# One-hots two score groups ahead and a column addition in four pieces, on VectorE, in a graph and attention layer

### Which function is being tuned?

```python
def mix(inputs, ...):
    q = inputs @ Wq + bq
    k = inputs @ Wk + bk
    v = inputs @ Wv + bv
    att = softmax(einsum('bmc,bnc->bmn', q, k), axis=-1)
    att = att / (1e-9 + sum(att, axis=1, keepdims=True))
    out = v * sum(att, axis=1)[..., None]
    out = out @ Wo + bo
    ...
    return relu(out) + inputs

def gcn_conv(x, W, b, src, dst, n_nodes):
    ...
    norm = dinv[s] * dinv[d]
    out = segment_sum(norm[:, None] * (x @ W)[s], d, num_segments=n_nodes)
    return out + b

x = x + gnn(layernorm(x), edges, ...) + mix(layernorm(x), ...)
x = x + ffn_fp8(layernorm(x), W)
```

### What was edited?

The one-hots that VectorE makes stand two groups ahead in place of one. The column addition of the tile before is cut into four pieces of 1024 columns (the last 678), which stand in groups 4 to 7, each ahead of the group's maximum; before, it was one instruction behind the maximum of group 4. The counting of destinations (L994, in the first 16 tiles that have it) moves from behind groups 3 and 6 to behind groups 0 and 2. The lists of one-hots by engine become functions that return the same lists, and the buffer of squares grows to two slots a window, of which one is used.

```diff
--- before.py
+++ after.py
@@ -739,8 +739,15 @@
         at += RING * CHUNKS * CODES // 2
         ctile = regionB[:, at:at + NP].bitcast(F16).rearrange("p (b t n) -> p b t n", b=2, t=T)
         at += NP
-        squares = regionB[:, at:at + P].bitcast(F16).rearrange("p (b n) -> p b n", b=2)
-        ON_ACT, ON_POOL, ON_DVE = (0,), (1, 2), (3,)
+        squares = regionB[:, at:at + 2 * P].bitcast(F16).rearrange("p (b s n) -> p b s n", b=2, s=2)
+        ON_DVE = (3,)
+        LEAD = 2
+
+        def on_act(u):
+            return (0,)
+
+        def on_pool(u):
+            return (1, 2)
 
         def column(table, t, u, q):
 
@@ -866,14 +873,17 @@
                 def source_squares(t, u):
                     n = t * WPT + (u + 1)
                     act.wait_ge(att_low, n)
-                    act.activation(squares[:, u % 2], col16[:, 0:P], ACT.Square, bias=column(low, t, u, ON_ACT[0]),
-                                   scale=-1.0).then_inc(att_square, 1)
+                    for q in on_act(u):
+                        ins = act.activation(squares[:, u % 2, q], col16[:, 0:P], ACT.Square, bias=column(low, t, u, q),
+                                             scale=-1.0)
+                    ins.then_inc(att_square, 1)
 
                 def source_onehots(t, u):
                     n = t * WPT + (u + 1)
                     act.wait_ge(att_square, n)
                     act.wait_ge(att_count, n)
-                    act.activation(lowhot[:, u % RING, ON_ACT[0]], squares[:, u % 2], ACT.Relu, bias=ones[:],
+                    n = len(on_act(u))
+                    act.activation(lowhot[:, u % RING, 0:n], squares[:, u % 2, 0:n], ACT.Relu, bias=ones[:],
                                    scale=-1.0).then_inc(att_low, 1)
 
                 def windows(t, b, between):
@@ -927,7 +937,7 @@
 
                     n = t * WPT + (u + 1)
                     wait_apart(pool, att_count, n, passed)
-                    for q in ON_POOL:
+                    for q in on_pool(u):
                         ins = pool.tensor_scalar(lowhot[:, u % RING, q], col16[:, 0:P], column(low, t, u, q),
                                                  None, ALU.is_equal)
                     ins.then_inc(att_pool, 1)
@@ -991,6 +1001,8 @@
 
                     g, j = divmod(i, WIN)
                     at = slice(g * SUBS, (g + 1) * SUBS)
+                    if i > 0:
+                        dve.wait_ge(att_found, i)
                     dve.tensor_scalar(matches, distance[:, at].rearrange("p r e -> p (r e)"), float(j), None, ALU.is_equal,
                                       ALU.add, accum_out=found[:, g, j:j + 1]).then_inc(att_found, 1)
 
@@ -998,9 +1010,11 @@
 
                     dve.wait_ge(att_acc, t + 1)
                     for g, (a, n) in enumerate(GROUPS):
-                        if g < NG - 1 or t < T - 1:
+                        if g < NG - LEAD or t < T - 1:
                             for v in range(WPG):
-                                code_onehots(t, (g + 1) * WPG + v)
+                                code_onehots(t, (g + LEAD) * WPG + v)
+                        if t > 0 and g >= NG - NQ:
+                            add_columns(t - 1, 1 - b, g - (NG - NQ))
                         dve.wait_ge(att_s, t * NG + (g + 1))
                         dve.tensor_scalar(score[:, b, a:a + n], ps[:, 2 + g % SB, 0:n], 1.0, None, ALU.mult, ALU.max,
                                           accum_out=mx[:, b, g:g + 1]).then_inc(att_sc, 1)
@@ -1016,25 +1030,29 @@
                     dve.tensor_tensor(soft[:, b, 2:3], rowbias[:, one], soft[:, b, 1:2], ALU.subtract
                                       ).then_inc(att_nb, 1)
 
-                def add_columns(t, b):
-                    dve.wait_ge(att_e, t * NQ + NQ)
-                    dve.tensor_reduce(soft[:, b, 3:4], rowsums[:, b], AX.X, ALU.add).then_inc(att_rz, 1)
-                    dve.wait_ge(att_rz, t * 3 + 1)
-                    dve.reciprocal(soft[:, b, 4:5], soft[:, b, 3:4]).then_inc(att_rz, 1)
-                    dve.wait_ge(att_rz, t * 3 + 2)
-                    dve.tensor_tensor(soft[:, b, 4:5], soft[:, b, 4:5], rowmask[:, t:t + 1], ALU.mult
-                                      ).then_inc(att_rz, 1)
-                    dve.wait_ge(att_rz, t * 3 + 3)
-                    dve.wait_ge(att_acc, t + 2)
-                    dve.scalar_tensor_tensor(out=acc, in0=score[:, b], scalar=soft[:, b, 4:5], in1=acc,
-                                             op0=ALU.mult, op1=ALU.add).then_inc(att_acc, 1)
+                def add_columns(t, b, part):
+                    if part == 0:
+                        dve.wait_ge(att_e, t * NQ + NQ)
+                        dve.tensor_reduce(soft[:, b, 3:4], rowsums[:, b], AX.X, ALU.add).then_inc(att_rz, 1)
+                        dve.wait_ge(att_rz, t * 3 + 1)
+                        dve.reciprocal(soft[:, b, 4:5], soft[:, b, 3:4]).then_inc(att_rz, 1)
+                        dve.wait_ge(att_rz, t * 3 + 2)
+                        dve.tensor_tensor(soft[:, b, 4:5], soft[:, b, 4:5], rowmask[:, t:t + 1], ALU.mult
+                                          ).then_inc(att_rz, 1)
+                        dve.wait_ge(att_rz, t * 3 + 3)
+                        dve.wait_ge(att_acc, t + 2)
+                    a, n = PARTS[part]
+                    ins = dve.scalar_tensor_tensor(out=acc[:, a:a + n], in0=score[:, b, a:a + n], scalar=soft[:, b, 4:5],
+                                                   in1=acc[:, a:a + n], op0=ALU.mult, op1=ALU.add)
+                    if part == NQ - 1:
+                        ins.then_inc(att_acc, 1)
 
                 dve.memset(acc, 0.0).then_inc(att_zero, 1)
                 dve.wait_ge(att_zero, 1)
                 dve.sem_inc(att_acc, 2)
                 g_split(0, 0)
                 g_split(1, 1)
-                for u in range(WPG):
+                for u in range(LEAD * WPG):
                     code_onehots(0, u)
                 row_maximum(0, 0, lambda g: None)
                 for t in range(1, T - 1):
@@ -1043,10 +1061,8 @@
                     def midway(g):
                         if g == 1:
                             g_split(t + 1, 1 - b)
-                        if g == NG // 2:
-                            add_columns(t - 1, 1 - b)
-                        if g in (3, 6) and (t - 1) * 2 < QW * WIN:
-                            count_degrees((t - 1) * 2 + (g == 6))
+                        if g in (0, 2) and (t - 1) * 2 < QW * WIN:
+                            count_degrees((t - 1) * 2 + (g == 2))
                     if t == T - 4:
                         dve.wait_ge(att_degout, 32)
                         dve.tensor_scalar(deg[:], deg[:], 1.0, None, ALU.add).then_inc(att_deg, 1)
@@ -1055,13 +1071,14 @@
                         dve.tensor_reduce(missed[:, 0:1], deg[:], AX.X, ALU.add).then_inc(recount_sum, 1)
                     row_maximum(t, b, midway)
                 link = chain(dve, dve_steps)
-                row_maximum(T - 1, 1, lambda g: add_columns(T - 2, 0) if g == NG // 2 else None)
+                row_maximum(T - 1, 1, lambda g: None)
                 dve.wait_ge(dinv_ready, 1)
                 row_factors(link)
                 dve.wait_ge(recount_all, 1)
                 link(dve.tensor_scalar(missed[0:1, 1:2], ps[0:1, 0, 0:1], float(E + NP), None, ALU.not_equal))
                 dve.tensor_copy(recount[0:1], missed[0:1, 1:2]).then_inc(recount_flag, 1)
-                add_columns(T - 1, 1)
+                for part in range(NQ):
+                    add_columns(T - 1, 1, part)
                 link(dve.memset(cs[:], 0.0))
                 last = N - (T - 1) * P
                 for bank in range(-(-T // K)):
```

### Where does the old version spend its time?

How to read it: one execution, slowest core, us unless ns; L and a number is a source line. 1 busy time by engine, 2 the same in 40 slices (tenths; PEclk the granted TensorE clock), 3 DMA queues, 4 the chain that set the end, 5 groups by cost and what they waited for, 6 DMA issues and landing times. The chain is left out here.

```text
span 2113.6 us, 37108 instructions
## 1 busy us (share of the span) xinstructions
PE 1921.0 (91%) x11577; PEld 990.5 (47%) x11582; DVE 1449.3 (69%) x4482; ACT 826.4 (39%) x2167; POOL 952.1 (45%) x1289
## 2 busy tenths in 40 slices
PE   7577899999999999999789999999999999999965
PEld 4333555555555555555444444444444444444422
DVE  8798699999999999989832432332333466666677
ACT  1322577777777777777712011111111000000037
POOL 2155788898888888889600000000000122222223
PEclk9699999999999999999999999999999999999989
DMA  7133011100111111111111111111211233333369
GB/s 245 45 125 119 30 39 39 39 37 22 39 38 39 39 39 39 39 39 39 38 38 40 62 70 56 68 62 56 74 56 56 96 114 114 114 120 127 116 195 122
DMA packets 57730, 152.33 MB, mean 72 GB/s; under 512 B 16543, under 2 KB 16543, under 8 KB 57599
## 3 DMA queue, kind: packets, MB, share of 16 engines
q1 hardware_dynamic: 39967, 117.83, 15.6%
q10 hardware_dynamic: 12672, 23.07, 3.5%
q0 software_dynamic: 4960, 9.83, 3.1%
HBM read 97.61 MB, written 53.10 MB: 71 GB/s over the span
## 5 line engine op out<-in xcount | busy, mean ns | idle before, releaser
L931 POOL TENSOR_SCALAR regionB<-col,regionB 128x128 f16<-128x128 f16 x960 | 712.9, 759 | 83.1 <-PE ps L820 79.8
L809 PE MATMUL ps<-regionA,regionZ 128*128 128x512 f16 (+1 forms) x2880 | 609.2, 361 | 0.4 <-DVE regionZ L977 0.2
L809 PEld LDWEIGHTS ps<-regionA,regionZ 128*128 128x128 f16 x2880 | 262.0, 98 | 252.3 <-DVE regionZ L977 0.4
L1359 PE MATMUL ps<-regionB,regionZ 128*128 128x512 f16 x1710 | 376.7, 381 | 0.0
L1359 PE MATMUL ps<-regionA,regionZ 128*128 128x512 f16 x1710 | 375.4, 380 | 0.0
L983 DVE TENSOR_SCALAR regionB<-col,regionB 128x120 f16<-128x120 f16 x1920 | 372.8, 271 | 0.3 <-issue 0.3
L1507 POOL TENSOR_TENSOR wide<-veps,half 128x1 f32<-128x1 f32 x30 | 16.5, 551 | 559.2 <-DVE veps L1451 559.2
L1359 PEld LDWEIGHTS ps<-regionA,regionZ 128*128 128x128 f16 x1710 | 167.5, 98 | 203.1 <-issue 2.2
L1359 PEld LDWEIGHTS ps<-regionB,regionZ 128*128 128x128 f16 x1710 | 167.9, 98 | 200.9 <-issue 4.0
L888 ACT CAST regionB<-ps 128x240 f16<-128x240 f32 x480 | 170.9, 356 | 214.5 <-PE ps L820 214.5
L1444 DVE SCALAR_TENSOR_TENSOR regionZ<-ps,f_z,rows 128x512 f32<-128x512 f32 x30 | 22.5, 751 | 281.1 <-PE ps L1360 281.1
(11 more groups left out here) (239 smaller groups left out, 2027.3 us busy)
## 6 DMA issues: line engine op xcount, KB each, us to landing
regionZ<-counts_dram SPq DMA_DIRECT2D x60, 960.0 KB, 4.7
counts_dram<-regionB SPq DMA_DIRECT2D x30, 928.0 KB, 3.7
regionZ<-in_x ACTq DMA_DIRECT2D x58, 256.0 KB, 2.6
mix_dram<-regionZ SPq DMA_DIRECT2D x30, 256.0 KB, 2.0
regionZ<-mix_dram ACTq DMA_DIRECT2D x30, 256.0 KB, 2.9
out<-regionB SPq DMA_DIRECT2D x30, 256.0 KB, 3.1
out<-regionZ POOLq DMA_DIRECT2D x30, 256.0 KB, 4.6
regionA<-in_W SPq DMA_DIRECT2D x3, 1024.0 KB, 18.7
```

Of the source, the lines that this page charges most:

```text
L809: ins = pe.matmul(ps[:, 2 + g % SB, 0:n], gparts[:, b, l, k, :], xparts[:, r, k, a:a + n], start=(k == 0 and l == 0 and r == 0), stop=(k = ...
L931: ins = pool.tensor_scalar(lowhot[:, u % RING, q], col16[:, 0:P], column(low, t, u, q), None, ALU.is_equal)
L1359: pe.matmul(ps[:, b, :], cbuf[:, b, i, :], y[:, i, h, :], start=False, stop=False)
```

### What were the times without the change?

| what | us |
|---|---|
| time, median of 3 runs | 2117.92 |
| lowest and highest of them | 2115.68, 2119.03 |
| the profiled execution: its own time | 2115.47 |
| the profiled execution: span | 2113.6 |
| busy in the span: TensorE, VectorE, ScalarE, GpSimd | 1921.0, 1449.3, 826.4, 952.1 |
| from 220 to 1060 us: TensorE, VectorE, ScalarE, GpSimd busy | 775.55, 759.03, 613.58, 729.00 |
| the same 840 us: TensorE's products waiting, put down to ScalarE, to GpSimd | 30.1, 21.0 |
| mean of one column addition (L1029), 30 in all | 4.125 |

### What was expected?

The prediction took the busier of TensorE and VectorE to bound the attention tile: 27.63 - 25.9 = 1.7 us per tile, times 29 tiles, 49 us, so 2117.9 - 49 = 2069 us, range 2054 to 2092.

### What happened to the run time?

New time over old: 0.9755, so faster.

| | before | after |
|---|---|---|
| time, median of 4 runs each on one chip, us | 2116.8 | 2064.86 |
| ratio, 95% interval | | 0.9755 [0.9738, 0.9772] |
| profiled execution: span, us | 2113.6 | 2062.8 |
| busy in the span: TensorE, VectorE, us | 1921.0, 1449.3 | 1908.4, 1446.6 |
| busy in the span: ScalarE, GpSimd, us | 826.4, 952.1 | 823.7, 920.8 |

The change made the kernel 2.5% faster, and all of it lies in the attention stage: 27 tiles, each 1.95 us shorter, are 52.7 us, and the profiled spans differ by 50.8 us. No instruction was taken away.

What follows compares the result with a forecast made beforehand.

Steps and rivals of the forecast that it cites:

- The cause of the wait: Attention stage, seventh score group: TensorE's 0.72 us wait, labelled GpSimd, is for VectorE's one-hots behind its 4.12 us column addition.
- The gain per tile: Attention stage: a tile goes from 27.63 to 25.9 us, 1.7 us less, times 29 tiles, 49 us.
- The floor: Attention tile: the busier engine bounds it, TensorE 26.0 us, VectorE 25.6 us, from busy time over 31 us.
- the first piece: Waits for the last exponential, ahead of its group's maximum; holds TensorE a few tenths at the last groups in some tiles.
- a way to a slower kernel: Pieces before maxima free score banks 1.1 us later; with exponentials' wait, TensorE held about 2 us per tile: 2127 us; slower 0.04.
- The extra instructions: Attention stage, VectorE: three more instructions add perhaps 0.2 to 0.3 us per tile, an estimate.
- GpSimd as a limit: Attention stage: GpSimd, locked out during the addition, might become the limit; the gain would shrink to some 25 us.

### Why was the prediction right, and where a step was off?

Forecast 2069 us (2054 to 2092), measured 2064.86 us. The cause was right. That the number came out within 4 us is in part luck: the new tile was reckoned from a floor 0.9 us too high, and a wait of 0.66 us in every tile was left out of the sum.

**The cause of the wait, right.** The prediction read TensorE's wait of 0.72 us behind the seventh score group as a wait for VectorE, whose one-hots stood behind a 4.12 us column addition in its queue, against the profile's label, which named GpSimd. This is the main cause of the outcome. In the tile of the kernel before that was read, all four late windows start 0.25 or 0.26 us after VectorE's one-hots for them, and GpSimd's for the first of them were done 9.7 us earlier. With half of GpSimd's one-hots left out of the kernel before, the 0.72 us wait stayed and the time fell by 4.7 us only, to 2113.86. With the one-hots two groups ahead and the addition whole the kernel took 2096.0 us, with the addition in pieces and the one-hots one group ahead 2094.1, with neither (but the counting of destinations moved, as in all of them) 2117.3, with both 2064.9. So the parts are worth 21.3 and 23.2 us alone and some 52 us together (the last by a comparison on another occasion, in which the kernel before took 2116.8 us, and 2118.6 in that of the others). They help each other because there are two waits in a row, for the one-hots and for the score bank: the lead alone lets the bank's wait grow to 1.55 us, the pieces alone leave the last window about 1 us late.

**The gain per tile, near.** 1.7 us were forecast, 1.95 us measured (27.64 to 25.69). Counted as 29 tiles, the forecast made 49 us; the 27 tiles from the second's last score group to the last but one's make 52.7 us, and small losses at the two ends of the stage leave 50.8 us between the two profiled spans (52 between the medians).

**The floor, wrong.** The prediction took the busier engine as the floor of the new tile, with 26.0 us for TensorE and 25.6 us for VectorE out of busy shares, and then put the extra instructions on VectorE's 25.6 to get 25.9, under the 26.0 that it had just given TensorE. Neither engine's total sets the tile: after the change TensorE still waits 0.38 us in each, and VectorE about 0.2 us in the first 16 and about 0.7 us in the later ones. With each piece behind its maximum in place of ahead of it, a late tile ran without any wait of TensorE in 25.03 us, so TensorE's work was overstated by a full microsecond. Busy time taken over 31 us, which is not a whole number of tiles, and with products whose modelled ends fill part of a wait, is not work per tile. Nor does VectorE's total set the tile: it is 25.69 us in the first 16 tiles and in the later ones alike, although only the first also count destinations.

**What does set it was priced too low.** Of the first piece, which waits for the last exponential and stands ahead of group 4's maximum, the prediction said that it would hold TensorE for "a few tenths" in some tiles, and left that out of the sum; as a way to a slower kernel it priced the same wait and the pieces at about 2 us a tile. It is in every tile, and it is the bound: VectorE starts on the row sums 15.6 us after the tile's first scores, in an early tile as in a late one (424.33 less 408.72, 758.35 less 742.75); then follow row sum, piece, maximum, one-hots, piece and maximum without a gap, and the last score group starts at 21.72 us instead of 21.07. The next tile starts 3.97 us behind it, and the sum is 25.69. That is 0.66 us a tile over the 25.03 us without a wait. Placing the pieces behind the maxima took the kernel to 2054.1 us, 10.7 us better, with the same instructions (on another occasion, in which the kernel before took 2117.4 us). It is not more because in the first 16 tiles VectorE, now without any wait, has 25.5 us of its own work.

**The extra instructions, a little low.** 0.2 to 0.3 us were allowed. From start to the next start the pieces take 1.20, 1.20, 1.19 and 0.83 us, 4.42 in place of 4.04, so 0.4 us.

**GpSimd as a limit, not met.** After the change the profile puts no wait of TensorE down to GpSimd. Its instructions were in fact held up by the long addition, but eight windows of lead hid that.

### What carries over to other kernels?

Where two engines are both over 90% busy, look for the one long instruction in the in-order queue of the engine that feeds the other, and follow what stands behind it: cutting it and moving the urgent work ahead paid 52 us here, and each alone less than half. When a long job is cut, try each piece behind the instruction that frees a buffer, not ahead of it: that order alone was worth 10.7 us here. A wait for several semaphores carries one name only; compare its end with the ends on the other engines (here VectorE's, by the same 0.25 us four times in a tile), and take the work per tile from starts in stretches without waits rather than from busy shares.

### What did the runs show of the hardware?

A GpSimd instruction can stand still for nearly the whole of a VectorE instruction. The spread of the 960 one-hots of GpSimd (durations in ns: least, median, most), before and after the change:

```profile
L931 POOL TENSOR_SCALAR regionB<-col,regionB x960: 596/635/4431, 218.3 to 1038.6; 128x128 f16<-128x128 f16 x192
```

```profile
L941 POOL TENSOR_SCALAR regionB<-col,regionB x960: 593/637/1653, 218.9 to 990.3; 128x128 f16<-128x128 f16 x192
```

With the 4.12 us addition the longest took 3.8 us more than the median; with pieces of 1.27 us, 1.0 us more. One such stretch can be timed in the kernel before with half of GpSimd's one-hots left out: two of them that began at 518.32, 2.1 us before the end of an addition (516.30 and 4.13), took 3.25 us together, where the two before took 1.18. The Trainium skill, SBUF — State Buffer, section "SBUF: two separate sides", says that VectorE and GpSimd share one pair of ports as an exclusive lock, held for the whole instruction, which a VectorE instruction with two inputs in SBUF contends for against a GpSimd instruction that reads SBUF. The addition has two such inputs and the one-hots read SBUF, and these rows agree with it. GpSimd's busy time fell by 31 us (952.1 to 920.8) with the change, and it goes with the pieces: from 220 to 1040 us it is 725.7 us with the addition whole and one-hots two groups ahead and 727.9 us with neither part, against 694.8 us with the pieces alone and 698.8 us after the change. Cutting the long instruction gave GpSimd about 1 us a tile, which no engine here was waiting for. Why the total lockout shrinks, and not only its longest stretch, is not settled by these runs.
